# Second expert weights loaded by GpSimd in half-size pieces, with the weight casts chained

### Which function is being tuned?

```python
xn = layernorm(x)
# attention: out = Re(cumsum(v * rotor) * conj(rotor)) ... @ Wo
for e in range(8):                       # x_flat: 8192 x 1024
    h = gelu(x_flat @ w1[e] + b1[e])     # w1[e]: 1024 x 4096
    y = h @ w2[e] + b2[e]                # w2[e]: 4096 x 1024
    out = out + where(expert_idx == e, expert_w, 0)[:, None] * y
x = x + attention(xn) + out
```

### Which lines change?

Three things change. The w2 piece is halved (4 instead of 8 blocks of 128 rows), and the ring has 8 slots in place of 4, so its bytes are the same; there are now 512 loads and 128 casts of w2 of 512 KB, in place of 256 and 64 of 1 MB. The w2 loads move from SyncE's queue to GpSimd's. Every cast now first waits until the cast before it on the same semaphore has landed (one semaphore for each expert modulo 4, another for the attention weights). GpSimd still issues 2 and 4 pieces at a time, so the smaller pieces cover fewer bytes; what an expert still lacks when its first w2 load comes up is cast right there.

```diff
-    KCG = min(8, NCO)
+    KCG = min(4, NCO)
...
-    W2SLOTS = min(4, max(1, NKCG * NH))
+    W2SLOTS = min(8, max(1, NKCG * NH))
...
                     pc = cast_pieces[cast_idx[0]]
                     cast_idx[0] += 1
+                    if pc[0] in ("kv", "wo"):
+                        wg.need(g, D["gcast"].tok)
+                    else:
+                        wg.need(g, D["gcw%d" % (pc[1] % 4)].tok)
...
+                        wg.need(g, D["gcast"].tok)
                         D["gcast"].inc(g.dma_start(
                             bass.AP(wvc, j * P * KT * P,
...
-                    @block.sync
-                    def _(y, e=e, hh=hh, kcg=kcg, up=up, slot=slot):
+                    @block.gpsimd
+                    def _(g, e=e, hh=hh, kcg=kcg, up=up, slot=slot):
                         if up >= W2SLOTS:
-                            wy.need(y, tok_t_w2free[up - W2SLOTS])
-                        wy.need(y, tok_cast_w2[e])
-                        tok_g_w2p[up] = D["yp%d" % slot].inc(y.dma_start(
+                            wg.need(g, tok_t_w2free[up - W2SLOTS])
+                        wg.need(g, tok_cast_w2[e])
+                        tok_g_w2p[up] = D["gp%d" % slot].inc(g.dma_start(
```

More of the change, by code:

```diff
@@ L193, in build_program @@
                "gsetup", "ywk0", "ywk1", "ywv0", "ywv1", "ywo",
-               "yp0", "yp1", "yp2", "yp3", "gcw0", "gcw1", "gcw2", "gcw3",
+               "gp0", "gp1", "gp2", "gp3", "gp4", "gp5", "gp6", "gp7",
+               "gcw0", "gcw1", "gcw2", "gcw3",
                "yw10", "yw11", "yw12", "gcast", "gcastw"):
```

### What did one profiled run look like?

The page is one execution under the profiler, slowest core; times in us unless marked ns, Lnnn a source line. Parts: engine busy times, 40 slices in busy tenths (PEclk is TensorE's granted clock), DMA queues, the critical chain, the costliest instruction groups (busy, mean ns, idle before and its releaser), DMA issues.

```text
span 6390.5 us, 51162 instructions; the slowest of 8 cores (6331.6 to 6390.5 us)
## 1 busy us (share of the span) xinstructions
PE 4204.0 (66%) x17870; PEld 1851.0 (29%) x18224; DVE 1427.6 (22%) x2651; ACT 2075.9 (32%) x2496; POOL 125.4 (2%) x151
## 2 busy tenths in 40 slices
PE   1022377776677777677677677877777777877773
PEld 0012233332233333233233233333333333333331
DVE  2233212111111211111111232022221322113221
ACT  0011223333343333233333433233333334233330
POOL 1000000000000000000000000000000000000000
PEclk9999988888898888888898888989899988988897
DMA  7999854445455554434445555533333332333233
GB/s 93 121 120 116 151 139 115 124 126 135 122 148 151 148 138 132 132 120 116 129 135 141 139 144 139 160 119 123 111 116 130 114 117 90 125 122 111 106 112 138
DMA packets 333739, 809.96 MB, mean 127 GB/s; under 512 B 65960, under 2 KB 241320, under 8 KB 266928
## 3 DMA queue, kind: packets, MB, share of 16 engines
q1 hardware_dynamic: 181616, 666.14, 31.8%
q0 software_dynamic: 151872, 140.54, 16.7%
HBM read 930.36 MB, written 157.29 MB: 170 GB/s over the span
## 4 chain that ended last, share of the span: by engine, by line
PE 50%; ACT 20%; DMA 14%; DVE 8%; issue 5%; SPq 1%; DVEq 0%; ACTq 0%; another core or an unknown queue 0%
PE f_y L953 25%; PE f_h L903 19%; ACT L112 10%; DMA w1ring<-w1c 8%; ACT f_h L112 4%; DMA ln_x<-xfh 2%; PE a_kv L617 2%; PE a_kv L622 2%; DMA ln_x<-xown 1%; ACT a_bnt L112 1%; DVE ln_stg L112 1%; ACT a_bnp L112 1%; DMA o_x<-xown 1%; PE ln_tr L398 1%; DVE a_bth L112 1%
## 5 line engine op out<-in xcount | busy, mean ns | idle before, releaser
L903 PE MATMUL f_h<-f_xn,w1ring 128*128 128x512 bf16 x8031 | 2010.7, 405 | 1339.9 <-ACT f_h L112 788.3
L112 ACT ACT_TABLE_LOAD x688 | 882.7, 1283 | 4007.8 <-PE f_h L903 2369.5
L953 PE MATMUL f_y<-f_w,f_h 128*128 128x512 bf16 x8025 | 1776.6, 380 | 60.7 <-DVE accf L112 51.7
L903 PEld LDWEIGHTS f_h<-f_xn,w1ring 128*128 128x128 bf16 x8192 | 812.5, 103 | 2529.4 <-issue 1771.3
L953 PEld LDWEIGHTS f_y<-f_w,f_h 128*128 128x128 bf16 x8192 | 801.6, 98 | 1029.5 <-issue 73.0
L112 ACT ACTIVATE f_h<-f_h,b_s 128x512 bf16<-128x512 f32 x1024 | 703.7, 687 | 80.4 <-PE f_h L903 30.6
L112 DVE TENSOR_SCALAR a_tA<-a_bnp 128x512 f32<-128x512 f32 x64 | 27.3, 427 | 2165.9 <-ACT a_bnt L112 2165.9
L112 DVE SCALAR_TENSOR_TENSOR accf<-f_y,se_tm,accf 128x512 bf16<-128x512 f32 x224 | 168.1, 750 | 1289.2 <-PE f_y L953 1281.8
L398 PE MATMUL ln_tr<-ident_s,ln_xn 128*128 128x128 f32 x256 | 62.1, 424 | 437.6 <-DVE ln_xn L112 437.6
L112 DVE TENSOR_TENSOR_SCAN a_cb<-a_p,carries,consts 128x512 f32<-128x512 f32 x256 | 328.5, 1283 | 27.6 <-DVE a_p L112 1.4
L398 PEld LDWEIGHTS ln_tr<-ident_s,ln_xn 128*128 128x128 f32 x256 | 50.2, 224 | 447.8 <-issue 447.8
(11 more groups left out here) (68 smaller groups left out, 1380.1 us busy)
## 6 DMA issues: line engine op xcount, KB each, us to landing
f_w<-w2c SPq DMA_DIRECT2D x256, 1024.0 KB, 5.7
w1ring<-w1c SPq DMA_DIRECT2D x256, 1024.0 KB, 5.5
w1c<-w POOLq DMA_DIRECT2D x64, 1024.0 KB, 25.0
w2c<-w POOLq DMA_DIRECT2D x64, 1024.0 KB, 23.1
f_xn<-xnscr SPq DMA_DIRECT2D x32, 1024.0 KB, 12.2
a_wk<-wkc SPq DMA_DIRECT2D x64, 256.0 KB, 6.0
a_wv<-wvc SPq DMA_DIRECT2D x64, 256.0 KB, 6.5
ln_x<-xfh SPq DMA_DIRECT2D x16, 512.0 KB, 6.5
```

The costliest lines, as they stand in the source:

```text
L112: ins = fn(*a, **k)
L903: ins = t.matmul(hps[ctg % NHPS][:, 0:FCH], w1ring[:, slot * KT * W1CO + kt * W1CO + ct * P: slot * KT * W1CO + kt * W1CO + (ct + 1) * P], ...
L953: ins = t.matmul(yps[tt][:, 0:MMW], hsb[:, kc * FCH + tt * P: kc * FCH + (tt + 1) * P], w2ring[:, slot * KCG * MMW + k2 * MMW: slot * KCG ...
```

### How fast was the old version?

| quantity | value |
|---|---|
| time, median of 2 runs | 6664.3 us (6408.44 and 6920.15) |
| profiled execution, its own time | 6392.06 us |
| profiled execution, its span | 6390.5 us |
| mean granted TensorE clock, cores 0 to 7 | 0.894 to 0.898 of full speed |
| TensorE matmul busy | 4204.0 us (66%) |
| ScalarE busy | 2075.9 us (32%) |
| VectorE busy | 1427.6 us (22%) |
| GpSimd busy | 125.4 us (2%) |

### Did it help?

The edit saved 8.4% of the run time.

The changed kernel takes 0.9158 of the time of the kernel before, with a 95% interval of 0.9129 to 0.9186. The profiled span went from 6390.5 to 5855.4 us, 535.1 us less.

What follows compares the result with a forecast made beforehand. TensorE was taken to set the pace, standing still for a w1 load at each of 32 step ends. The terms summed as 6400 - 480 - 100 - 40 + 60 = 5840 us, range 5680 to 6150.

Steps and rivals of the forecast that it cites:

- stage one: Before the steps: its 60 chained cast pieces come to about 630 us, inside its 780.
- waits for attention weights: Attention loads held in SyncE's same in-order queue: freeing them may give 40 us.
- stalls by casts ahead of the w2 loads: At each expert's start from the fifth on, 6 to 8 more casts, about 90 us in all; 60 us of stalls allowed.
- The w1 term: At 32 step ends TensorE waits for the first w1 block, 511 us over the span; about 480 us taken off.
- The clock term: In the eight matmuls after each step-end gap the clock falls; without the gap 3 us a step, 100 us, saved.
- The strongest case against: Chained casts still need 23.1 us: stalls of 350 us once and 170 four times, about 6870 us; slower by over 2%: 0.06.

### Why the prediction held

The main cause of the measured 8.4% is the order of SyncE's queue. In the kernel before, each step's first w2 loads waited for slots that the end of the step before freed, and the next w1 block could be issued only behind them, so TensorE stood still for that load at the step ends: at 30 of them, 466.2 us in all, and in the changed kernel at none. With these w2 loads put behind the w1 loads, on the same engine (and the casts counted on more semaphores), the kernel took 5956.9 us, beside 6373 to 6398 of the kernel before. The same change of place between two kernels that both chain their casts (each cast waits until the one before it has landed), and are otherwise alike, took the time from 6325 to 6364 us to 5885 and 5910. With the w2 loads of the changed kernel put back on SyncE it rose to 6560 us. TensorE's waits for w1 in these kernels, in us, summed row by row from their timelines (core 0; core 4 in the last row):

| kernel | at step ends | first block of all | later in a step |
|---|---|---|---|
| before | 466.2 | 38.1 | 36.5 |
| before, casts chained | 462.3 | 40.2 | 39.6 |
| w2 loads behind the w1 loads on SyncE | 0 | 17.8 | 66.2 |
| the same, casts chained | 0 | 17.6 | 38.9 |
| w2 loads on GpSimd, 1 MB pieces, not chained | 0 | 34.0 | 214.9 |
| w2 loads on GpSimd, half-size pieces, not chained | 0 | 25.0 | 113.6 |
| changed | 0 | 22.6 | 94.5 |
| changed, w2 loads back on SyncE | 755.8 | 34.2 | 16.3 |

Wherever the w2 loads stand ahead on SyncE, the waits at the step ends are there, and nowhere else; of the 755.8 us in the last row 383 are four long waits for casts. The last column differs too. With 1 MB pieces on GpSimd, not chained, the kernel kept 214.9 us there and took 6030 to 6074 us; with half-size pieces it kept 113.6, and by what the smaller pieces act no run shows.

The second cause is stage one, which the chained casts and the smaller pieces end about 80 us earlier. With only the chained casts added to the kernel before, it ended 73 us earlier.

Point by point, on core 0 of the two profiled executions:

| term | predicted | measured |
|---|---|---|
| waits for the w1 block | -480 | -423.6 (540.8 to 117.2) |
| clock behind the gap | -100 | -52.4 (f_h 2010.7 to 1972.8, attention 255.5 to 239.8, f_y +1.2 us busy) |
| waits for attention weights | -40 | -60.3 |
| stalls by casts ahead of the w2 loads | +60 | +15.5 |
| waits for Gelu on ScalarE | none | +50.7 (788.3 to 839.0) |
| not divided, in the steps | none | +10.2 |
| stage one, to the first f_h matmul | none | -80.3 (763.6 to 683.3) |
| behind the last f_y matmul | none | +5.1 |
| sum | -560 | -535.1 |

- That TensorE stands still at the step ends, and that the load of a w1 block can go out during f_y: right, as the touching f_y and f_h matmuls show, and the 5956.9 us of the kernel in which the w2 loads went behind the w1 loads.
- The w1 term was taken from the chain, 8% of the span, nearly whole. The waits at the step ends did go whole, 466.2 us, and the wait for the first block of all fell from 38.1 to 22.6. But the waits at blocks later in a step rose from 36.5 to 94.5 us. So this step was 56 us too large.
- The clock term was mis-sized by half. I guessed 3 us a step, 100 in all; the first eight f_h matmuls behind a gap took 3.38 us and without it 1.74, a difference of 1.64, 52 us over 32 steps. TensorE's busy times fell by 52.4 us, but 15.7 of these are the attention branch's matmuls, which had waits of their own, and 37.9 are f_h's, some of whose waits are left. The eight matmuls already held nearly all of the loss: behind the gap of this row the granted clock was 0.56 over 3243.70 to 3247.20 us and 1.00 over 3247.20 to 3251.00. The Trainium skill's page "TensorE: Matmul & The Clock Gate", section "Part 1: The HAM clock gate (the "warmup" mystery)", puts the clock gate's idle and busy states at 1.2 and 2.4 GHz. The trace agrees: 0.42 us for each matmul behind the gap and 0.22 without it, about two to one.
- Stage one was predicted unchanged, since its casts would be done in time. They were, but that was the wrong question: the casts share the DMA engines with the loads of x. By 680 us the kernel before had moved 52.76 MB on GpSimd's queue at a 69.5% share of the DMA engines, the changed one 41.77 MB at 49.1%, and VectorE's waits for tiles of x over stage one fell from 200.6 us (157.5 + 43.1) to 135.2 (127.7 + 7.5). With only the chained casts added to the kernel before it was 52.13 MB at 59.8%, 126.0 us of such waits, and the first f_h matmul at 690.6 us. This step failed, by 80 us, on the good side.
- A cost that I had not seen is the waits for ScalarE's Gelu, 50.7 us more. They also rose, to 837.9 us, where the w2 loads went behind the w1 loads, and stayed at 785.8 where only the chained casts were added: they come with the gaps' going. My reading, which no run tested, is that the attention branch's ScalarE work had partly run inside the gaps.
- The casts ahead of the w2 loads: chained, a half-size w2 cast landed in 7.1 us and a w1 cast in 12.0 (estimates 7 and 13). The six to eight extra casts at an expert's start cost TensorE 15.5 us, where I had allowed 60. The strongest case against, that chained casts would still take 23.1 us each, did not come: with only the chained casts added, a w2 cast of 1 MB landed in 11.3 us, so about half of the 23.1 us had been the other casts in flight.
- That the sum came within 25 us of the measured 535.1 is in part luck. The w1 and clock terms were 104 us too large together, and the Gelu waits and the two small rows without a forecast took 66 us more; stage one, the waits for attention weights and the stalls came out 145 us better than predicted and covered most of it.

### What carries over to other kernels?

In an in-order queue, the wait of one transfer is a wait of every transfer behind it: list, for each queue, what stands ahead of the load that the critical path needs first, and what event frees that. Putting the patient loads behind the urgent ones on the same engine gave 430 of the 460 us that the steps gained here. Moving them to another engine, with pieces of 1 MB and unchained casts as before, gave 331. And look at what a transfer may have to wait for before you place it: the waits for late half-size casts cost TensorE 15.5 us on GpSimd's queue and 383 us on the queue that feeds TensorE's next block. Bulk background transfers cost the foreground even where they finish in time; with 1 MB pieces, issuing them one after another ended stage one 73 us earlier.

### What did the runs show of the hardware?

- Casts of 1 MB between two places in HBM took more time of the DMA engines when several were in flight. To 640 us, on cores 0 and 4, GpSimd's queue held 66.5 to 71.0% of the 16 engines for 47.9 to 52.7 MB in the three kernels with 1 MB pieces and no chain (8.4 to 9.0 us for each MB: share times 640 us, by MB), and 58.9 to 60.6% for 47.8 to 49.6 MB in the two with the chain (7.8 to 7.9 us). With half-size w2 pieces there was no such difference: 49.3% for 39.4 to 39.9 MB chained, 47.8 to 48.4% for 38.8 to 39.9 MB unchained. So it isn't the number in flight alone; what it is stays open.
- Behind a gap of 16.0 us on TensorE its first eight matmuls of 512 columns took 3.38 us, 1.64 more than without a gap, and the granted clock behind these was 1.00 again (3247.20 to 3251.00 us of the kernel before); the mean granted clock over the span rose from about 0.896 to 0.921.
